# Feed-forward tiles taken expert by expert, with seven experts' weights split in the feed-forward stage, and an earlier shift of five samples' token scores

## What was changed

The order of the tiles, the place of the splits, and the lag of five shifts.

Only the shared expert and expert 0 are split in the sample pipeline (6 high pieces on GpSimd in steps 21 to 26, 10 low pieces on VectorE in steps 23 to 32). The tiles go expert by expert: all 16 groups for one expert, then the next. For experts 1 to 7 the raw weights are loaded a second time, into the buffers of the frames and tokens, which are free by then; during the 16 tiles of expert e - 1 (for expert 1, those of expert 0), ScalarE makes three high pieces and VectorE five low pieces of the next expert. The block copy is made for every tile (144 in place of 32), and the results are stored during the last expert's tiles in place of after every group. The score shift of samples 0 to 4 is issued in step n + 4 of SyncE's queue in place of n + 5.

```diff
-HI_SPLITS = {21 + m: ("w2", m) for m in range(5)}
-HI_SPLITS.update({26 + m: ("w3", m) for m in range(12)})
-HI_SPLITS.update({38 + m: ("w1", m) for m in range(12)})
-LO_SPLITS = {23 + m: ("w2", m) for m in range(5)}
-LO_SPLITS.update({28 + m + m // 4 * 4: ("w3", m) for m in range(8)})
-LO_SPLITS.update({40 + m: ("w1", m) for m in range(8)})
-OVERWRITES = {18: (5, 5), 27: (17, 13), 45: (29, 21)}
+EARLY = (E, 0)
+HI_SPLITS = {21 + m: (("w2", "w3", "w1")[m // 2], EARLY[m % 2]) for m in range(6)}
+LO_SPLITS = {23: ("w2", E, 0), 24: ("w2", 0, 0)}
+LO_SPLITS.update({25 + m: (("w3", "w1")[m // 4], EARLY[m // 2 % 2], m % 2) for m in range(8)})
+OVERWRITES = {18: (2, 2), 27: (4, 6), 45: (6, 10)}
+HI_TILES = {4: "w3", 6: "w1", 8: "w2"}
+LO_TILES = {7: ("w3", 0), 8: ("w3", 1), 9: ("w1", 0), 10: ("w1", 1), 11: ("w2", 0)}
...
+def tile_of(n):
+    return (n, E) if n < NG else ((n - NG) % NG, (n - NG) // NG)
+def next_expert(n):
+    e = (n - NG) // NG + 1
+    return e if n >= NG and e < E else None
+def his(e):
+    return 6 + 3 * e
+def los(e):
+    return 10 + 5 * e
...
+        again = {"w1": wins[:, :, 0:2, :].rearrange("p r l d -> p r (l d)").rearrange("p r (a i) -> p r a i", a=3),
+                 "w3": wins[:, :, 2:4, :].rearrange("p r l d -> p r (l d)").rearrange("p r (a i) -> p r a i", a=3),
+                 "w2": xT[:, :, 0, 0:D]}
...
-                shift_scores(it - 5)
+                if it - 4 <= 4:
+                    shift_scores(it - 4)
+                if it - 5 > 4:
+                    shift_scores(it - 5)
...
-            def copy_last_block(k):
-                if k < 2 * NG:
-                    g = k % NG
-                    if k < NG:
+            def copy_last_block(n):
+                if n < NE * NG:
+                    g, e = tile_of(n)
+                    if n < NG:
                         sp.wait_ge(s["z2T_copied"], TB * (g + 1))
-                    if k >= 3:
-                        sp.wait_ge(s["h3_psum"], k - 2 if k < NG + 3 else NG + E * (k - NG - 2))
-                    sp.dma_start(zd[R:128, k % 3, :].rearrange("p (b n) -> p b n", b=TB),
-                                 z2T[0:R, TB * g:TB * g + TB, 1, :]).then_inc(s[f"zd_in{k % 3}"], 16)
+                    if n >= 3:
+                        sp.wait_ge(s["h3_psum"], n - 2)
+                    sp.dma_start(zd[R:128, n % 3, :].rearrange("p (b n) -> p b n", b=TB),
+                                 z2T[0:R, TB * g:TB * g + TB, 1, :]).then_inc(s[f"zd_in{n % 3}"], 16)
+            def load_expert(e):
+                if e >= 3:
+                    sp.wait_ge(s["ffn_hi"], his(e - 2))
+                    sp.wait_ge(s["ffn_lo"], los(e - 2))
+                for name, src in (("w3", w3), ("w1", w1)):
+                    sp.dma_start(again[name][:, e % 2, :, :],
+                                 src.rearrange("p (a n) -> p a n", a=3)[:, :, e * I:(e + 1) * I]
+                                 ).then_inc(s[f"expert_in{e % 2}"], 16)
+                sp.dma_start(again["w2"][:, e % 2, :], w2[:, e, :]).then_inc(s[f"expert_in{e % 2}"], 16)
             sp.wait_ge(s["q_hi"], NU * B)
             sp.wait_ge(s["max_done"], NU * B)
             for r in range(RING):
                 sp.wait_ge(s[f"spread{r}"], 16 * 6 * ((B - 1 - r) // RING + 1))
-            for k in range(NG + 3):
-                copy_last_block(k)
             def store(first, count):
                 for rows in (slice(0, 112), slice(112, P)):
                     sp.dma_start(out[first:first + count, rows, :].rearrange("b p d -> p b d"),
                                  res[rows, first:first + count, :]).then_inc(s["stored"], 16)
-            for g in range(NG - 1):
-                sp.wait_ge(s["acc_done"], E * (g + 1) + NG)
-                store(TB * g, TB)
-                copy_last_block(NG + 3 + g)
+            LATE = 5
+            first_last = NG + (E - 1) * NG
+            for n in range(NE * NG + LATE - 1):
+                copy_last_block(n)
+                if n == NG:
+                    sp.wait_ge(s["half_done"], B)
+                    sp.wait_ge(s["tok_psum"], B)
+                    load_expert(1)
+                    load_expert(2)
+                if n > NG and n % NG == 0 and n // NG + 1 < E:
+                    load_expert(n // NG + 1)
+                g = n - first_last - LATE
+                if g >= 0:
+                    sp.wait_ge(s["acc_done"], first_last + g + 1)
+                    store(TB * g, TB)
...
-                    name, m = HI_SPLITS[it]
+                    name, e = HI_SPLITS[it]
                     pool.wait_ge(s["ffn_scaled"], 1)
                     if name == "w2":
-                        part = slice(2 * m, min(2 * m + 2, NE))
-                        pool.tensor_scalar(w2_hi[:, part, :], w2_raw[:, part, :], inverse[:, W2:W2 + 1], None,
+                        pool.tensor_scalar(w2_hi[:, e, :], w2_raw[:, e, :], inverse[:, W2:W2 + 1], None,
                                            ALU.mult).then_inc(s["ffn_hi"], 1)
                     else:
-                        (c, raw, hi, lo), tile = ffn[name], m // 4
-                        cols = slice(m % 4 * FW // 12, (m % 4 + 1) * FW // 12)
-                        pool.tensor_scalar(hi[:, tile, cols], raw[:, tile, cols], inverse[:, c:c + 1], None,
+                        c, raw, hi, lo = ffn[name]
+                        cols = slice(e * I, (e + 1) * I)
+                        pool.tensor_scalar(hi[:, :, cols], raw[:, :, cols], inverse[:, c:c + 1], None,
...
+            def expert_hi(name, e):
+                if name == HI_TILES[4]:
+                    act.wait_ge(s[f"expert_in{e % 2}"], 16 * 3 * ((e + 1) // 2))
+                if name == "w2":
+                    act.activation(w2_hi[:, e, :], again["w2"][:, e % 2, :], ACT.Copy,
+                                   scale=inverse[:, W2:W2 + 1]).then_inc(s["ffn_hi"], 1)
+                else:
+                    c, raw, hi, lo = ffn[name]
+                    act.activation(hi[:, :, e * I:(e + 1) * I], again[name][:, e % 2, :, :], ACT.Copy,
+                                   scale=inverse[:, c:c + 1]).then_inc(s["ffn_hi"], 1)
             for n in range(2, NE * NG):
                 silus(n, n % 2)
                 inner_his(n, n % 2)
+                if next_expert(n) and n % NG in HI_TILES:
+                    expert_hi(HI_TILES[n % NG], next_expert(n))
...
+            def lo_half(name, e, half_, raw):
+                c = {"w1": W1, "w3": W3, "w2": W2}[name]
                 if name == "w2":
-                    part = slice(2 * m, min(2 * m + 2, NE))
-                    dve.scalar_tensor_tensor(w2_lo[:, part, :], w2_raw[:, part, :], inverse[:, W2:W2 + 1], w2_hi[:, part, :],
-                                             ALU.mult, ALU.subtract).then_inc(s["ffn_lo"], 1)
+                    out_, left, hi_part, rows = w2_lo[:, e, :], raw, w2_hi[:, e, :], slice(0, 128)
                 else:
-                    (c, raw, hi, lo), tile = ffn[name], m // 4
-                    cols = slice(m % 4 * FW // 12, (m % 4 + 1) * FW // 12)
-                    rows, src = (slice(0, 128), 0) if tile == 0 else (slice(0, R), 1) if c == W1 else (slice(R, 128), 2)
-                    dve.scalar_tensor_tensor(lo[rows, tile, cols], raw[rows, src, cols], inverse[rows, c:c + 1],
-                                             hi[rows, src, cols], ALU.mult, ALU.subtract).then_inc(s["ffn_lo"], 1)
+                    hi, lo = ffn[name][2:4]
+                    cols = slice(e * I, (e + 1) * I)
+                    rows, src = ((slice(0, 128), 0) if half_ == 0 else
+                                 (slice(0, R), 1) if name == "w1" else (slice(R, 128), 2))
+                    out_, left, hi_part = lo[rows, half_, cols], raw[rows, src, :], hi[rows, src, cols]
+                dve.scalar_tensor_tensor(out_, left, inverse[rows, c:c + 1], hi_part,
+                                         ALU.mult, ALU.subtract).then_inc(s["ffn_lo"], 1)
+            def split_lo(name, e, half_):
+                dve.wait_ge(s["ffn_hi"], 2 * ("w2", "w3", "w1").index(name) + EARLY.index(e) + 1)
+                lo_half(name, e, half_, w2_raw[:, e, :] if name == "w2" else ffn[name][1][:, :, e * I:(e + 1) * I])
+            def expert_lo(name, e, half_):
+                dve.wait_ge(s["ffn_hi"], his(e - 1) + ("w3", "w1", "w2").index(name) + 1)
+                lo_half(name, e, half_, again[name][:, e % 2])
...
-            def experts(g, last=False):
-                for e in range(E):
-                    n = NG + E * g + e
-                    if not (last and e == E - 1):
-                        inners(n + 1, 1 - e % 2)
-                    accumulate(n, g, e, e % 2)
-            for g in range(NG):
-                experts(g, last=(g == NG - 1))
+            for n in range(NG, NE * NG):
+                g, e = tile_of(n)
+                if n < NE * NG - 1:
+                    inners(n + 1, (n + 1) % 2)
+                accumulate(n, g, e, n % 2)
```

(28 more changed lines are left out.)

## The program it belongs to

```python
A = tanh(text @ W_w.T + W_b + b);  scores = A @ V_w + V_b
sw = scores[:, idx]                      # windows of 4, stride 2 -> 127 tokens
attended = sum(softmax(sw) * text[:, idx]);  h = attended @ P_w.T + P_b
h = h + attention(layernorm(h))          # 12 heads, latent rank 64
x2 = layernorm(h)
# feed-forward: 8 experts, the best 2 weighted by cw, others have weight 0
h1 = einsum('td,eid->tei', x2, w1);  h3 = einsum('td,eid->tei', x2, w3)
y = einsum('tei,edi,te->td', silu(h1) * h3, w2, cw)
z = silu(x2 @ sw1.T) * (x2 @ sw3.T) @ sw2.T
out = h + y + z
```

## The kernel as it stood

| | |
|---|---|
| median of three runs | 1026.62 us (1025.52 to 1026.66) |
| the profiled execution's own time | 1025.71 us |
| its span in the profile | 1023.9 us |
| busy: TensorE (PE) / VectorE (DVE) | 966.0 us (94%) / 807.9 us (79%) |
| busy: ScalarE (ACT) / GpSimd (POOL) | 692.7 us (68%) / 618.7 us (60%) |
| mean granted TensorE clock | 0.994 |
| chain that ended last: PE / DVE / issue / POOL / ACT / DMA | 60% / 17% / 8% / 5% / 4% / 3% |
| in that chain, DMA score<-score | 1% |
| DMA, mean over the span | 90 GB/s |

### One profiled run, no edit

The page is one execution under the profiler, slowest core; times in us unless marked ns, Lnnn a source line. Parts: engine busy times, 40 slices in busy tenths (PEclk is TensorE's granted clock), DMA queues, the critical chain, the costliest instruction groups (busy, mean ns, idle before and its releaser), DMA issues.

```text
span 1023.9 us, 27302 instructions
## 1 busy us (share of the span) xinstructions
PE 966.0 (94%) x8611; PEld 690.7 (67%) x8611; DVE 807.9 (79%) x2576; ACT 692.7 (68%) x1715; POOL 618.7 (60%) x1057
## 2 busy tenths in 40 slices
PE   4599999999999999999998899999999999999997
PEld 3578877778877888888775455656555556556564
DVE  4499888899889988888886598777776777777776
ACT  1279988899989999999997534454444444444543
POOL 3477778888888888777863434444444444444443
PEclk9999999999999999999999899999999999999999
DMA  6556555555555556656533000000000000000001
GB/s 199 183 146 159 149 147 146 144 152 153 149 144 147 146 145 164 153 148 163 142 88 79 14 19 11 20 18 20 18 19 20 19 18 20 19 20 19 19 17 32
DMA packets 82956, 91.81 MB, mean 90 GB/s; under 512 B 28319, under 2 KB 73983, under 8 KB 82559
## 3 DMA queue, kind: packets, MB, share of 16 engines
q1 hardware_dynamic: 82383, 85.64, 32.4%
q10 hardware_dynamic: 432, 4.42, 1.1%
HBM read 43.79 MB, written 6.24 MB: 49 GB/s over the span
## 4 chain that ended last, share of the span: by engine, by line
PE 60%; DVE 17%; issue 8%; POOL 5%; ACT 4%; DMA 3%; SPq 3%; POOLq 0%; DVEq 0%; ACTq 0%
PE tok_b L1181 12%; PE s_bank L1181 9%; PE pool_b L1181 8%; PE max_b L1181 6%; PE lat_b_ L1181 6%; PE q_bank L1181 5%; PE ctx_b L1181 4%; PE turn_b L1181 4%; PE ctx_b L1338 3%; DVE row_max L961 2%; DVE res L1044 2%; DMA q_b<-max_hlT 2%; DVE stats L1009 2%; SPq L300 1%; DMA score<-score 1%
## 5 line engine op out<-in xcount | busy, mean ns | idle before, releaser
L503 POOL TENSOR_TENSOR q_b<-q_b,q_a 128x254 f16<-128x254 f32 x288 | 187.0, 670 | 259.4 <-ACT q_a L704 259.3
L704 ACT ACTIVATE q_a<-q_b 128x254 f16<-128x254 f32 x288 | 115.7, 415 | 111.5 <-DVE q_b L1032 111.5
L961 DVE TENSOR_REDUCE row_max<-max_b 127x4 f32<-127x508 f32 x192 | 131.4, 684 | 35.1 <-PE max_b L1181 33.2
L1181 PE MATMUL tok_b<-w_tok_s,xT 96*128 96x192 f32 (+1 forms) x512 | 121.4, 364 | 21.3 <-DVE score L885 14.3
L649 ACT ACTIVATE stage<-s_bank,exp_scale 127x508 f32<-127x508 f32 x192 | 131.7, 686 | 13.9 <-PE s_bank L1181 12.9
L1032 DVE SCALAR_TENSOR_TENSOR q_b<-lat_b_,inner_scale,q_a 128x254 f32<-128x254 f32 x144 | 62.7, 477 | 90.2 <-ACT q_a L693 90.0
L693 ACT ACTIVATE q_a<-tok_b,power 128x508 f32<-128x508 f32 x72 | 49.2, 683 | 108.6 <-PE tok_b L1181 108.6
L1181 PEld LDWEIGHTS tok_b<-w_tok_s,xT 96*128 96x128 f32 (+1 forms) x512 | 89.0, 206 | 24.4 <-issue 16.9
L405 POOL TENSOR_TENSOR wins<-wins,win_e 127x768 f32<-127x768 f32 x64 | 93.4, 1460 | 19.4 <-issue 11.9
L954 DVE TENSOR_TENSOR q_lows<-q_bank,q_pair 128x254 f16<-128x254 f32 x192 | 79.3, 413 | 4.7 <-ACT q_pair L629 2.1
L629 ACT ACTIVATE q_pair<-q_bank 128x254 f16<-128x254 f32 x192 | 72.5, 378 | 10.2 <-PE q_bank L1181 8.4
(11 more groups left out here) (198 smaller groups left out, 3046.8 us busy)
## 6 DMA issues: line engine op xcount, KB each, us to landing
wins<-in_x SPq DMA_DIRECT2D x64, 384.0 KB, 3.3
q_a<-q_pair SPq DMA_DIRECT2D x256, 95.2 KB, 2.2
xT<-in_x_t SPq DMA_DIRECT2D x64, 192.0 KB, 3.7
q_b<-q_lows SPq DMA_DIRECT2D x128, 95.2 KB, 2.2
out<-res SPq DMA_DIRECT2D x15, 336.0 KB, 2.6
z2T<-in_w ACTq DMA_DIRECT2D x2, 1728.0 KB, 7.5
q_pair<-z2T SPq DMA_DIRECT2D x32, 63.5 KB, 2.4
score<-score SPq DMA_DIRECT2D x64, 1.0 KB
```

Of the source, the lines that this page charges most:

```text
L503: pool.tensor_tensor(inner_lo[:, half_, part], inner[:, half_, part], inner_hi[:, half_, part], ALU.subtract).then_inc(s["inner_lo_done"], 1)
L704: act.activation(inner_hi[:, half_, part], inner[:, half_, part], ACT.Copy).then_inc(s["inner_hi_done"], 1)
L961: dve.tensor_reduce(row_max[:, n % 2, :].rearrange("p (a q) -> p q a", a=2)[:, 2 * u:2 * u + 2, :], max_bank[0:P, 0:UW].rearrange("p (q a ...
L1181: return pe.matmul(out_, lhsT, rhs, start=start, stop=stop)
```

## A guess before measuring

The prediction took TensorE to set the feed-forward pace, with splits slowing the sample pipeline and late shifts the start. Gains of 7.5 + 4.5 - 1.0 = 11.0 us took 1026.6 to 1015.6 us, range 1010 to 1021.

## Measured

Change in run time: -1.2%.

The change took the kernel from 1026.64 us to 1014.49 us (medians of four runs each; 1010.42 to 1017.97 us after). The ratio is 0.9879, with a 95% interval from 0.9857 to 0.9901: 12.2 us less. Measured a second time beside other kernels on another occasion, the same change gave a ratio of 0.9890 (0.9857 to 0.9923), 1019.35 us against 1029.45 us. The profiled execution is the fastest of the first four (1010.42 us, span 1008.6 us), so its gain of 15.3 us of span is more than the median's.

A forecast was written before the change was run, and what follows sets the result against it.

The forecast's parts named there:

- the splits that leave the sample pipeline: Middle of the sample pipeline: splits cost about 10.3 us; removing seven of nine experts' splits saves about 8.0, counted as 7.5 us.
- the shifts at the start: Start: VectorE idles 2.91 and 1.86 us for shifted scores; issuing shifts one step earlier saves 4.8, counted as 4.5 us.
- the feed-forward stage: TensorE sets the pace, the moved pieces fit beside it; 1 us charged for waits at the first second load.
- The step that fell: Sample pipeline: GpSimd gets a 1.01 us piece in nearly every step, ahead of its part of the next step's normalization.
- The strongest way to a slower time: Routed tiles: block copy or VectorE's low pieces hold TensorE 0.15 us in each of 128, 19 us, about 1034; slower 0.05.

## Afterwards

### Why the prediction was right in its time and short in its reason

The prediction was 1015.6 us, from three terms: 7.5 us for the splits that leave the sample pipeline, 4.5 us for the shifts at the start, and 1 us against it in the feed-forward stage. Measured were 1014.49 us, 12.2 us less than before, and on the second occasion 1019.35 us, 10.1 us less than before; both lie in the range.

**The main cause** is that seven of nine experts' split pieces no longer lie in the steps of the sample pipeline. Such a step lasts 7.53 us when nothing but TensorE bounds it. Before, of the twelve steps with a high piece on GpSimd (1.0 us) and a low piece on VectorE (0.6 to 0.76 us), seven lasted 8.05 to 8.07 us, four 8.36 to 8.93 and one 7.97. Over the 16 steps between samples 29 and 45 the lead grew by 8.1 us in the fastest profile of the changed kernel, and by 4.6 us in its second one, where copies that landed late made single steps longer. Put back into the changed kernel as spare work, both sets together made the steps 8.08 us again, and its median 5.2 us longer.

**The size of that term** was worked out from rates of matmuls in two stretches of the same profile, 10.45 per us with the splits and 10.97 without. It needs no knowledge of the mechanism, and the result agrees: the order by experts alone, with late shifts, took 0.57% off (0.35 to 0.80), which is 5.9 us, and 7.5 us lies inside that interval. Part of this is luck. The stretch taken as free of splits has them up to 380.5 us, and behind that the rate is 11.2 per us from 390 to 470 us and 10.97 from 400 to 470 us; by the first the same sum gives 11.6 us in place of 8.0. Counted in whole steps of before, 8.13 us each from sample 18 to 45 and 7.65 us from sample 47 to 63, it gives 10.1 us. Between samples 18 and 45 the fastest profile gained 9.8 us and the second one, with its late copies, 6.4 us.

**The step that fell** is the reason given for it: that GpSimd's piece stands ahead of its part of the next normalization; of VectorE's low pieces in the sample pipeline nothing was said. GpSimd's pieces alone do cost that: steps of 7.98 us. But VectorE's low pieces alone, put back as spare work, cost as much, 7.97 us, although VectorE waits for about 0.7 us in a step of the changed kernel. Those 0.7 us lie at the start of the step (0.50 and 0.23 us ahead of two row maxima, until TensorE's results come), and the piece stands later, between the last maximum and its split for which TensorE waits. With both sets it is 8.08 us, not 8.42. So there were two loops, each longer than TensorE's step and nearly equal, and the last 0.10 us is GpSimd's pooling addition, which takes 0.70 us in place of 0.60 beside VectorE's piece. By these steps, taking one set out would have left about 7.97 us, a fifth of the gain of 0.55 us. The change took both out, and a forecast from the rates holds whichever loop it was.

**The start** was sized rightly. The two waits of 2.91 and 1.86 us for a shifted score are gone, and the fourth window maximum starts 4.77 us earlier. With the earlier shift alone the kernel took 1022.05 us against 1026.81 us, so in the medians what is won there is kept. A single execution can lose it again: in the second profile of the changed kernel the lead of 4.77 us at sample 3 was 0.85 us at sample 12. With the late shifts put back into the changed kernel the same stretch took 2.9 us longer than before, so this loss isn't the earlier shift's doing.

A page of the Trainium skill bears on the 7.39 us that one of these copies of 1 KB took in the kernel before from issue to landing: "DMA: Bandwidth & Descriptors", in its section on why a DMA increments its semaphore by 16, says that a copy over 127 partitions issued this way runs on a single engine. No run here shows which engines the copy used, and no number above rests on it.

**The feed-forward stage** was charged 1 us and cost 0.2 us in the two profiles (443.9 us against 443.7 us). 24.5 us of pieces on VectorE and ScalarE and 112 more block copies lie wholly beside a TensorE that is busy for 399.2 of 400 us. The strongest way to a slower time, TensorE held up in each of the 128 routed tiles, didn't come about: no wait of TensorE for a block copy or a weight stands among the waits of that stage.

### What to carry to other kernels

Compare the rate of the bounding engine in stretches with and without the extra work: the difference is the price, even where the chain behind it is unknown. Take whole steps for that, and make sure that those without the extra work really have none: here moving the start of the stretch from 400 to 390 us raised the price from 8.0 to 11.6 us. When two engines near their limit both carry the extra work, their delays needn't add up, so moving one of them alone may return almost nothing; put each back alone and both together to see it, and read the length of the steps, since the times of whole runs may spread too much to tell. Work fits beside a bounding engine without cost if it isn't ahead of something that this engine waits for in the same step; the sum of idle time doesn't tell that, the place of the idle time does.

### What the runs showed of the hardware

In these kernels VectorE and GpSimd hold each other up. In the kernel with VectorE's pieces put back, GpSimd's pooling addition took 596 ns in the median of steps without such a piece, and 692 to 697 ns in the twelve where one ran beside it. In one of these the piece ended 0.24 us after that addition had begun (307.89 + 0.77 against 308.42 us). The other way round, VectorE's split of the row maxima (127 x 12) takes 0.15 us in the steps of before that last 8.05 to 8.07 us. In the four that last 8.36 to 8.93 us it takes 0.45 to 0.46 us: it starts during a subtraction of GpSimd and ends 0.02 to 0.03 us after it. In the chain of waits of one of these steps the split makes up 0.39 us in place of 0.08, which is the 0.3 us by which the step is longer. That split, with the subtraction:

```profile
299.46 0.46 DVE L978 SCALAR_TENSOR_TENSOR max_hl<-row_max,max_hl 127x12 f16<-127x12 f32 x1
```

```profile
299.35 0.55 POOL L492 TENSOR_TENSOR z<-xn,z 127x192 f16<-127x192 f32 x1
```

The Trainium skill's page "SBUF — State Buffer", in "Who interferes with whom" and its terms, says that VectorE and GpSimd share a pair of ports under an exclusive lock, that a VectorE instruction with two inputs in SBUF contends for it with a GpSimd instruction that reads SBUF, and that the loser is blocked in full. The trace agrees for VectorE's split, which ends when GpSimd's subtraction does; GpSimd's addition was held up by only 0.10 us of an overlap of 0.24 us.

Copies of the same size landed unevenly: the copy of the queries' low parts takes 2.2 us from issue to landing in the median, yet single ones took 3.9 to 4.7 us and held TensorE up by 1.4 to 2.3 us, in five kernels: the changed one run again, those with one part of the change alone, and those with GpSimd's or VectorE's pieces put back. Eight runs of the changed kernel spread over 12 us, and seventeen of the kernel before, on the same occasion, over 7 us. That shorter steps make this worse isn't shown, since the kernel with both sets put back, whose steps are as long as before, waits for such copies too, 1.5 us at the longest.
